# Context stage of a decoder layer: weights loaded during the projection before it, and products of one head's 64 rows

## What was changed

The three weights of the context stage get views into `delta`, a tile of the mixer that nothing reads after the scan; they are loaded behind the reload of x at the start of W_out. The mask is loaded at the start of the scan stage. The gathered rows of the experts (`got`), which had memory of their own, use `delta` later. K and V lie two heads to a tile with no zeros, copied out with one instruction in place of two. VO and G multiply 64 rows at a time, the even head in rows 0 to 63 and the odd head in rows 64 to 127, alternately and into two different banks; both banks' copies wait for the pair. G takes both batches in one matmul of 154 columns in place of two of 77. The diff, cut:

```diff
@@ stage_context
-        wq = sb("wq", [P, KD, H * DH])
-        wkv = sb("wkv", [P, KD, 2 * H * DH])
-        wo = sb("wo", [P, H // 2, D])
+        wkv, wq, wo, mask = mem["wkv"], mem["wq"], mem["wo"], mem["mask"]
-        kvT = sb("kvT", [P, 2 * H, NB * S2])
+        kvT = sb("kvT", [P, H, NB * S2])
+        G_PAIRS = ((0, 3), (3, 6), (6, 8))
+        J_END = J_G + KD * 2 * len(G_PAIRS)
+        def ready(eng, job):
+            for j0, j1 in ((J_VO, J_WQ), (J_G, J_END)):
+                if j0 <= job < j1:
+                    job = j0 + (job - j0) // 2 * 2 + 1
+            eng.wait_ge(filled, job + 1)
...
         def _(sp):
-            for i in range(WKV):
-                cols = slice(i * (2 * H * DH // WKV), (i + 1) * (2 * H * DH // WKV))
-                sp.dma_start(wkv[:, :, cols], ...).then_inc(ld_wkv[i], 16)
-            sp.dma_start(mask[:], ...).then_inc(ld_mask, 16)
-            sp.dma_start(wo[:], ...).then_inc(ld_wo, 16)
-            sp.dma_start(wq[:], ...).then_inc(ld_wq, 16)
...
-        def _(pool):
-            nc.gpsimd.memset(kvT[:], 0.0).then_inc(kv_zeroed, 1)
...
-                pe.wait_ge(ld_wkv[(job - J_KV) * WKV // (J_VO - J_KV)], 16)
...
             for b in range(NB):
-                for hp in range(H // 2):
-                    emptied(pe, job - BANKS)
+                for hp in range(0, H // 2, 2):
+                    for e in range(2):
+                        emptied(pe, job + e - BANKS)
                     for s in range(2):
-                        last = nc.tensor.matmul(bank[job % BANKS][0:S2, s * D:(s + 1) * D], kvT[:, H + 2 * hp + s, b * S2:(b + 1) * S2],
-                                                wo[:, hp, :], start=True, stop=True)
+                        for e in range(2):
+                            rows = slice(e * DH, (e + 1) * DH)
+                            last = nc.tensor.matmul(bank[(job + e) % BANKS][0:S2, s * D:(s + 1) * D], kvT[rows, H // 2 + hp + s, b * S2:(b + 1) * S2],
+                                                    wo[rows, hp + s, :], start=True, stop=True)
...
-            for b in range(NB):
-                for k in range(KD):
-                    for h0, h1 in HEAD_GROUPS:
-                        for h in range(h0, h1):
-                            last = nc.tensor.matmul(bank[job % BANKS][:, (h - h0) * S2:(h - h0 + 1) * S2], wqT[:, h // 2, k * P:(k + 1) * P],
-                                                    kvT[:, h, b * S2:(b + 1) * S2], start=True, stop=True)
+            for k in range(KD):
+                for q0, q1 in G_PAIRS:
+                    for q in range(q0, q1):
+                        for e in range(2):
+                            rows = slice(e * DH, (e + 1) * DH)
+                            last = nc.tensor.matmul(bank[(job + e) % BANKS][:, (q - q0) * NB * S2:(q - q0 + 1) * NB * S2], wqT[rows, q, k * P:(k + 1) * P],
+                                                    kvT[rows, q, :], start=True, stop=True)
...
@@ copies
-                to = kvT[:].rearrange("p (r e) n -> p r e n", e=2)
-                return [(to[e * DH:(e + 1) * DH, rb:rb + 2, e, :], both[e * DH:(e + 1) * DH], 1.0) for e in range(2)]
+                return [(kvT[:, rb:rb + 2, :], both, 1.0)]
...
@@ stage_scan, sync engine
+            sp.dma_start(mem["mask"][:], io["mask_BxS2_bk1"]...).then_inc(ld_cx, 16)
...
             for i in range(N_DECAY):
                 sp.dma_start(x_again[i], x_blocks[:, i * L // D:(i + 1) * L // D, :]).then_inc(ld_x, 16)
-            sp.wait_ge(ld_cx, 16)
+            for to, name in (("wkv", "L0_xattn_Wkv"), ("wo", "L0_xattn_Wo"), ("wq", "L0_xattn_Wq")):
+                sp.dma_start(mem[to], io[name].rearrange("(k p) n -> p k n", p=P)).then_inc(ld_attention, 16)
+            sp.wait_ge(ld_attention, 16 * 3)
+            sp.wait_ge(ld_cx, 16 * 2)
...
@@ build
+        mem["delta"] = sb("delta", [P, NB, MB, L])
+        flat = mem["delta"][:].rearrange("p b m t -> p (b m t)")
+        KV, Q, O = KD * 2 * H * DH, KD * H * DH, H // 2 * D
+        mem["wkv"] = flat[:, 0:KV].rearrange("p (k n) -> p k n", k=KD)
+        mem["wq"] = flat[:, KV:KV + Q].rearrange("p (k n) -> p k n", k=KD)
+        mem["wo"] = flat[:, KV + Q:KV + Q + O].rearrange("p (k n) -> p k n", k=H // 2)
```

More of the change, by code:

```diff
@@ L65, in stage_context @@
         cx = mem["cx"]
-        wq = sb("wq", [P, KD, H * DH])
-        wkv = sb("wkv", [P, KD, 2 * H * DH])
-        wo = sb("wo", [P, H // 2, D])
+        wkv, wq, wo, mask = mem["wkv"], mem["wq"], mem["wo"], mem["mask"]
         cxT = sb("cxT", [P, KD, NB * S2])
         wqT = sb("wqT", [P, H // 2, D])
-        kvT = sb("kvT", [P, 2 * H, NB * S2])
+        kvT = sb("kvT", [P, H, NB * S2])
         vo = sb("vo", [S2, NB, H, D])
-        mask = sb("mask", [P, NB * S2], U8)
         sd = sb("sd1", [P, TB])
         bank = [ctx.enter_context(nc.psum_tensor(f"cbank{i}", [P, HALF], F32)) for i in range(BANKS)]
[L76 to L80, removed]
         filled = sem("filled")
@@ L90, in stage_context @@
         J_G = J_WQ + H // 4
-        J_END = J_G + NB * KD * len(HEAD_GROUPS)
+        G_PAIRS = ((0, 3), (3, 6), (6, 8))
[5 more added lines that the diff above has]
+            eng.wait_ge(filled, job + 1)
         def emptied(eng, job):
@@ L122, in _ @@
             sp.wait_ge(ld_vo, 16 * 3 * NB)
-        @block.gpsimd
-        def _(pool):
-            nc.gpsimd.memset(kvT[:], 0.0).then_inc(kv_zeroed, 1)
         @block.tensor
@@ L146, in _ @@
                 last.then_inc(filled, 1)
-            pe.wait_ge(ld_wo, 16)
             job = J_VO
@@ L152, in _ @@
             for b in range(NB):
-                for hp in range(H // 2):
-                    emptied(pe, job - BANKS)
+                for hp in range(0, H // 2, 2):
+                    for e in range(2):
+                        emptied(pe, job + e - BANKS)
                     for s in range(2):
-                        last = nc.tensor.matmul(bank[job % BANKS][0:S2, s * D:(s + 1) * D], kvT[:, H + 2 * hp + s, b * S2:(b + 1) * S2],
-                                                wo[:, hp, :], start=True, stop=True)
-                    last.then_inc(filled, 1)
-                    job += 1
-            pe.wait_ge(ld_wq, 16)
+                        for e in range(2):
+                            rows = slice(e * DH, (e + 1) * DH)
+                            last = nc.tensor.matmul(bank[(job + e) % BANKS][0:S2, s * D:(s + 1) * D], kvT[rows, H // 2 + hp + s, b * S2:(b + 1) * S2],
+                                                    wo[rows, hp + s, :], start=True, stop=True)
+                            if s == 1:
+                                last.then_inc(filled, 1)
+                    job += 2
             for job in range(J_WQ, J_G):
@@ L173, in _ @@
                 emptied(pe, before)
-            for b in range(NB):
-                for k in range(KD):
-                    for h0, h1 in HEAD_GROUPS:
-                        emptied(pe, job - BANKS)
-                        for h in range(h0, h1):
-                            last = nc.tensor.matmul(bank[job % BANKS][:, (h - h0) * S2:(h - h0 + 1) * S2], wqT[:, h // 2, k * P:(k + 1) * P],
-                                                    kvT[:, h, b * S2:(b + 1) * S2], start=True, stop=True)
-                        last.then_inc(filled, 1)
-                        job += 1
+            for k in range(KD):
+                for q0, q1 in G_PAIRS:
+                    for e in range(2):
+                        emptied(pe, job + e - BANKS)
+                    for q in range(q0, q1):
+                        for e in range(2):
+                            rows = slice(e * DH, (e + 1) * DH)
+                            last = nc.tensor.matmul(bank[(job + e) % BANKS][:, (q - q0) * NB * S2:(q - q0 + 1) * NB * S2], wqT[rows, q, k * P:(k + 1) * P],
+                                                    kvT[rows, q, :], start=True, stop=True)
+                            if q == q1 - 1:
+                                last.then_inc(filled, 1)
+                    job += 2
         def copies(job):
@@ L192, in copies @@
                 rb = 2 * (job - J_KV)
-                to = kvT[:].rearrange("p (r e) n -> p r e n", e=2)
-                return [(to[e * DH:(e + 1) * DH, rb:rb + 2, e, :], both[e * DH:(e + 1) * DH], 1.0) for e in range(2)]
+                return [(kvT[:, rb:rb + 2, :], both, 1.0)]
             if job < J_WQ:
-                b, hp = divmod(job - J_VO, H // 2)
-                return [(vo[:, b, 2 * hp:2 * hp + 2, :].rearrange("p s n -> p (s n)"), src[0:S2, :], 1.0)]
+                b, i = divmod(job - J_VO, H // 2)
+                hp, e = i // 2 * 2, i % 2
+                heads = vo[:, b, :, :].rearrange("p (q e) d -> p q e d", e=2)
+                return [(heads[:, hp:hp + 2, e, :], src[0:S2, :].rearrange("p (q d) -> p q d", q=2), 1.0)]
             if job < J_G:
@@ L200, in copies @@
                 return [(wqT[:, rb:rb + 2, :].rearrange("p r n -> p (r n)"), src[:], 1.0)]
```

(21 more changed lines are left out.)

## The computation

```python
# mixer, its end
y = y * jax.nn.silu(z)
x = _layernorm(x + residual + y @ W_out)
# cross attention
q = x @ Wq;  k, v = jnp.split(context @ Wkv, 2, axis=-1)       # heads of 64
sim = jnp.einsum('bhid,bhjd->bhij', q, k) * DH ** -0.5
sim = jnp.clip(jnp.where(mask, sim, max_neg), -5.0, 5.0)
out = jnp.einsum('bhij,bhjd->bhid', softmax(sim), v)
x = _layernorm(x + out @ Wo + bo)
```

## The kernel as it stood

| what | before |
|---|---|
| time, median of 3 executions | 1902.89 us (1898.21 to 1904.32) |
| profiled execution: its time / its span | 1896.02 / 1894.2 us |
| TensorE, weight loads, busy | 1546.6 us (82%), 1284.1 us (68%) |
| VectorE, ScalarE, GpSimd, busy | 1585.4, 1455.4, 1363.4 us |
| mean granted TensorE clock | 0.955 of full speed |

### One profiled run, no edit

The page is one execution under the profiler, slowest core; times in us unless marked ns, Lnnn a source line. Parts: engine busy times, 40 slices in busy tenths (PEclk is TensorE's granted clock), DMA queues, the critical chain, the costliest instruction groups (busy, mean ns, idle before and its releaser), DMA issues. The chain is left out here.

```text
span 1894.2 us, 31499 instructions
## 1 busy us (share of the span) xinstructions
PE 1546.6 (82%) x10500; PEld 1284.1 (68%) x10500; DVE 1585.4 (84%) x1544; ACT 1455.4 (77%) x2642; POOL 1363.4 (72%) x618
## 2 busy tenths in 40 slices
PE   7977777777778888777888877888887899998897
PEld 3434777777677777766777776777776776777584
DVE  6676999999999999989999999999998425553357
ACT  3657999999999999989999998999996023332242
POOL 0044999999899999979999997999998002220633
PEclk9977999999999999989999998999999979997999
DMA  3003333333323333323333342332333236000464
GB/s 119 9 6 108 109 111 111 106 105 112 122 91 112 108 106 109 134 78 106 108 111 111 111 134 79 110 107 107 111 112 122 90 109 212 0 0 1 149 196 134
DMA packets 84818, 192.88 MB, mean 102 GB/s; under 512 B 9091, under 2 KB 46175, under 8 KB 84719
## 3 DMA queue, kind: packets, MB, share of 16 engines
q1 hardware_dynamic: 81647, 183.13, 28.7%
q0 software_dynamic: 3072, 8.39, 1.5%
HBM read 165.90 MB, written 25.59 MB: 101 GB/s over the span
## 5 line engine op out<-in xcount | busy, mean ns | idle before, releaser
L889 POOL TENSOR_TENSOR prod<-x,C_all 128x1024 f32<-128x1024 f32 x512 | 1219.7, 2398 | 71.7 <-DVE x L804 54.8
L804 DVE TENSOR_TENSOR_SCAN x<-decay,inp 128x1024 f32<-128x1024 f32 x512 | 1149.3, 2270 | 15.0 <-ACT decay L692 5.3
L709 PE MATMUL inp<-ident,inT 128*128 128x128 f32 x4096 | 558.8, 280 | 259.6 <-DVE x L804 133.9
L686 ACT ACTIVATE inT<-duT,B_now 128x256 f32<-128x256 f32 x1792 | 741.5, 500 | 16.4 <-PE inp L709 16.4
L709 PEld LDWEIGHTS inp<-ident,inT 128*128 128x128 f32 x4096 | 451.4, 143 | 353.4 <-ACT inT L686 154.5
L692 ACT ACTIVATE decay<-delta,rates_now 128x1024 f32<-128x1024 f32 x512 | 559.5, 1143 | 11.0 <-DVE x L804 11.0
L717 PE MATMUL yT<-ident,prod 128*128 128x128 f32 x4096 | 538.4, 275 | 2.5 <-POOL prod L889 2.5
L717 PEld LDWEIGHTS yT<-ident,prod 128*128 128x128 f32 x4096 | 470.6, 143 | 5.7 <-POOL prod L889 3.4
L1061 POOL TENSOR_TENSOR p<-p,den 128x1232 f32<-128x1232 f32 x16 | 36.0, 2249 | 119.4 <-DVE den L1025 119.4
L797 DVE TENSOR_SCALAR inT<-duT,B_now 128x256 f32<-128x256 f32 x256 | 116.8, 457 | 0.2 <-PE inp L709 0.2
L489 POOL TENSOR_TENSOR delta<-pos,delta 128x1024 f32<-128x1024 f32 x8 | 18.8, 2354 | 126.4 <-DVE delta L557 126.4
(11 more groups left out here) (182 smaller groups left out, 1174.4 us busy)
## 6 DMA issues: line engine op xcount, KB each, us to landing
C_all<-C_dram SPq DMA_DIRECT2D x256, 512.0 KB, 3.7
xs_dram<-zero SPq DMA_DIRECT2D x2, 2944.0 KB, 17.7
eo_dram<-eo SPq DMA_DIRECT2D x46, 128.0 KB, 2.7
xs<-xs_dram SPq DMA_DIRECT2D x22, 256.0 KB, 3.0
sz_dram<-sz SPq DMA_DIRECT2D x8, 512.0 KB, 2.6
sz_q<-sz_dram SPq DMA_DIRECT2D x4, 1024.0 KB, 6.3
vo_dram<-vo SPq DMA_DIRECT2D x2, 1232.0 KB
vo_in<-vo_dram SPq DMA_DIRECT2D x2, 1152.0 KB
```

The source lines that it names most:

```text
L686: last = nc.scalar.activation(inT[n % N_T][:, c, :], chunks(quarter)[:, c, :], ACT.Identity, scale=B_now[s][:, c, col:col + 1])
L709: last = nc.tensor.transpose(inp[i % N_IN][:, c * P:(c + 1) * P], inT[n % N_T][:, c, k * P:(k + 1) * P], mem["ident"][:])
L804: nc.vector.tensor_tensor_scan(state[i % N_STATE][:], decay[i % N_DECAY][:], inp[i % N_IN][:], 0.0, ALU.mult, ALU.add).then_inc(scan_done, 1)
L889: nc.gpsimd.tensor_tensor(prod[i % N_PROD][:], state[i % N_STATE][:], C_all[n % N_C][:], ALU.mult).then_inc(prod_done, 1)
```

## A guess before measuring

TensorE was taken to bound the kernel where the change acts, about 1500 to 1559 us. Waits 4.8, behind VO 12 and VO 2 us made about 19 us off 1902.9: 1884 us predicted, between 1876 and 1894.

## On the chip

Run time went down by 1.2%.

| what | before | after |
|---|---|---|
| time, median of 4 executions each | 1900.55 us (1897.86 to 1904.32) | 1875.08 us (1873.61 to 1877.79) |
| ratio | | 0.9875, 95% interval 0.9851 to 0.9899 |
| profiled execution: its time / its span | 1896.02 / 1894.2 us | 1875.16 / 1873.3 us |

The kernel is 25.5 us faster by the medians, and 20.9 us by the spans of the two profiled executions (1894.2 - 1873.3).

What follows compares the result with a forecast made beforehand.

Steps and rivals of the forecast that it cites:

- The cap on G: Context stage's end: behind VO at most about 13 us come off, 12 counted, then VO's DRAM trip, not G, ends it.
- The waits: TensorE before VO: the 3.8 us wait for Wkv and 1.0 us for two-part copies go, 4.8 us.
- The term for VO: VO in the context stage: 14.0 us, near 7 if row halves work at once; 2 of the possible 7 us counted.
- G's own time: G, bound by weight loads: 64 instructions at the same 0.20 us take 12.9 us, down from 25.8, losing 13 us.
- the base: Whole kernel: the 1902.9 us from which the forecast took its saving of about 19 us.
- The sum of the terms: Whole kernel: 4.8 us of waits, 12 us behind VO and 2 us in VO, about 19 us.
- The slower case: Alternating halves don't pipeline: VO 24.3 us, G 25.5 us, kernel 1908 us; slower by over 0.3% given 0.03.

## Review

### Why the prediction was right in kind and 9 us too high

The forecast was 1884 us, in a range from 1876 to 1894; the measured median was 1875.08 us, 0.9 us below that range. The direction and the mechanism held: waits, VO and G get shorter, and a trip through DRAM limits what G's part is worth.

**The main cause of the gain.** The stage ends when VO has been through DRAM and back. The change lets VO end 10.6 us earlier (18.8 us after the context's first transpose, 29.4 before) and shortens G so that it no longer outlasts that trip; the attention now begins 21.2 us after VO and not 30.8, another 9.6 us. Together these are the 20.2 us by which the stage (from the context's first transpose to the attention's) fell, from 60.27 to 40.04 us. Putting back single parts of the change showed the shares. Late loads alone cost 4.65 us, of which 1.5 us are a slower start of the stage that two kernels with early loads had as well. VO over all rows alone cost 5.25 us. The other 10.3 us are nearly all the old G at a clock of 0.50 (25.82 us), which in the traced execution of the kernel before outlasted the trip: in a second traced execution the same G took 14.52 us at 1.00, the stage 50.60 us, 9.7 less, and the new G had nearly nothing to win.

**The cap on G was right.** The prediction said that behind VO not G but the trip would end the stage, so that 12 us of G's gain would count and the rest be lost. G lost 21.3 us, and TensorE then stood idle for 13.44 us. With the trip left out, that idle time fell to 1.96 us and the stage by 10.1 us. With the old G put back alone, 14.52 us in place of 4.47, the stage was 39.98 us, no longer than in the changed kernel. With the new G as the only change the stage fell by 11.7 us, the 12 us that had been forecast. There is luck in this: the 12 us were read from an execution whose G ran at 0.50, and the other traced execution would have given about 2.

**The waits were about right.** 4.8 us were forecast for the wait for Wkv and for the two-part copies. The two places still wait 0.5 us each for a copy, so 3.3 and 0.5 us came off, 3.8 in all.

**The term for VO was mis-sized.** It was given 2 of a possible 7 us, because no row showed whether two matmuls on different halves of the rows overlap, and because a shorter VO would only push its two stores together. VO fell from 14.0 to 7.1 us, with instructions as long as before (378 ns) at the same clock of 1.00, the two of a pair starting 6 ns apart: they overlap in full. The price was a longer trip by 2.1 us (21.2 us against 19.1 with the old VO), so VO was worth 5.25 us. That this is the two stores colliding fits their being closer together, but no run shows it apart. The Trainium skill, "TensorEngine Tiling (Array Packing)", Key Properties, says that different tiles can load weights and multiply in parallel. The traces agree: 14.0 to 7.1 us.

**G's own time was mis-sized.** Its 0.20 us per instruction was carried over as the price of a weight load, with less only if the clock held or two heads overlapped. Both came true. The old instructions take 14.52 / 128 = 0.113 us at 1.00, with the weight loads again busy nearly throughout (14.4 us), and the new ones, which also start in pairs, 4.47 / 64 = 0.070 us. G's forecast of 12.9 us was off by a factor of three, without harm, because both lengths hide behind the trip.

**The larger part of the miss is the base.** The sum of the terms, 19 us, was 1.9 us short of what the two traced executions differ by (20.9 us). But it was taken from 1902.89 us, the median of three executions, while the rows came from an execution of 1896.02 us, 6.9 us faster. 1896.02 - 19 is 1877.0, 1.9 us above the measured median. The step that failed is to take a saving read in one execution from the time of another. The kernel before has executions from 1884.20 to 1906.92 us, so how much the change saves depends on the execution. The new G as the only change lowered the median by 12.75 us, where the second trace of the kernel before leaves it about 2 us to win; so in most executions of that kernel G, or something that goes with it, costs more than in the second trace. Whether the change also narrows the spread is not shown: its own four executions lie within 4.2 us, but the ten with the new G alone spread over 15.6 us.

**The slower case did not come.** It had matmuls on alternating halves not pipelining at all, 24.3 us for VO. They took 7.1 us.

**Open.** What lowers the clock in G is not settled. The old G was traced in five executions and ran at 0.50 in one. Neither VO over all rows nor the wait for Wkv brought it in the one trace of each kernel that kept only one of them, and the second trace of the kernel before kept both and G ran at 1.00. That VO over all rows makes it more frequent is not excluded: with the new VO and the old G, two kernels' executions stayed within 6 us each but for one of eleven, with the old VO, the old G and early loads ten spread over 19 us. G's clock is not the whole spread either: with the old VO, the new G and early loads, four of ten executions took 1886 to 1889 us and six 1879.5 to 1880.9.

### What to carry to other kernels

Where two chains end a stage, here TensorE's and a trip through DRAM, find how much one can shrink before the other ends last, and spend the effort on what both have in front of them: here the loads and VO. Products with a contraction of 64 rows that were zero-padded to 128 can be issued in pairs on the two halves of the rows and into two banks; VO took half the time so. Before a saving is taken off a median, lay the profiled execution's own time beside it; if they differ, a phase may have run at another clock, and what the change saves differs with it. A second trace of the kernel before shows which phases do.

### What the runs showed of the hardware

- Two 64-row float32 matmuls on the two halves of the rows run at once: VO's 64 instructions took 14.01 us over 128 rows and 7.13 us over 64, at 1.00 in both, 1.96 times as fast. The two of a pair start 6 ns apart, and pairs follow each other every 216 ns, as single instructions did before.
- The granted clock of the same instructions differs between executions of one program. G took 25.82 us at 0.50 in one execution of the kernel before and 14.52 us at 1.00 in another, with the same 1.53 us wait ahead of it. The windows of the first one show the fall inside G, while TensorE was busy throughout; before it TensorE had been at 1.00 since about 1510 us:

```profile
1533.00:1534.00 1.00, 1.00 (x12) 1.00 (x10) 0.06 (x1) 0.00 (x0) 0.00 (x0) 1.00 0.73 244
1534.00:1535.00 1.00, 1.00 (x9) 1.00 (x7) 0.58 (x1) 0.00 (x0) 0.00 (x0) 0.66 0.74 261
1535.00:1537.00 2.00, 2.00 (x11) 2.00 (x11) 0.00 (x0) 0.49 (x1) 0.00 (x0) 0.50 0.33 114
```

It fell to the lower of the two levels, 1.2 GHz, and rose again between 1564 and 1566 us, in the attention's first scores. The Trainium skill, "TensorE: Matmul & The Clock Gate", What's actually happening, says that the number of slow matmuls at the start of one kernel varies from run to run. The traces show such a difference late in a kernel: nearly all of G's 128 instructions were slow in one execution and all fast in the other.
